# A four-layer adapter chain on eight cores: layer 0's adapter product in 98 rows, a new load order, and the residual folded into 22 weight chunks of layer 2

## The edit

Three things are changed. The first load is cut in two (x and the right half of chunk 0, then the left half), the index table goes on SyncE's queue as the third load, x comes in three pieces, and TensorE starts with the right half of chunk 0, whose diagonal block lies in the left half. The residual of the first 22 chunks of layer 2 (11 pairs) is folded into the weights by GpSimd, and their `keep_input` product is left out; ScalarE waits for the fold there. Layer 0's LoRA and bias are packed by tile: each tile of 128 rows belongs to two batches, so 32 rows of ranks, in three parts (upper x upper, lower x upper, value x lower) and two bias rows make 98 rows, and one product per bank in place of two; the low-rank product stands one chunk earlier.

```diff
+FOLDED_PAIRS = 11
+RANKS = 2 * RANK
+BIAS0 = 3 * RANKS
+ROWS0 = BIAS0 + 2
...
+        def diagonals(pair):
+            at = (FIRST2 + 2 * pair) % KT * P
+            both = raw_chunk(FIRST2 + 2 * pair, 2)
+            return bass.AP(tensor=both.tensor, offset=both.offset + at, ap=[both.ap[0], [FEATS + P, 2], [1, P]])
...
# SyncE
-            sp.dma_start(raw[:, (KT - 2) * TOK:KT * TOK + FEATS], first).then_inc(w_in[0], 16)
+            at = (KT - 2) * TOK
+            sp.dma_start(raw[:, at:at + FEATS], first[:, 0:FEATS]).then_inc(w_in[0], 16)
+            sp.dma_start(raw[:, at + FEATS:at + FEATS + BANK], first[:, FEATS:FEATS + BANK]).then_inc(first_left_in, 16)
+            sp.dma_start(index_in_sb, index).then_inc(index_in, 16)
             load(1)
-            sp.dma_start(x_raw(2, KT), xt).then_inc(x_in, 16)
-            load(*range(2, 10))
-            place_biases(0)
+            load_x(1)
+            load(2)
+            load_x(2)
+            sp.wait_ge(w_in[0], 16)
+            load(3)
+            sp.dma_start(bias_in_sb[:, :], bias).then_inc(bias_in, 16)
+            sp.dma_start(mask_sb[:, :], mask).then_inc(mask_in, 16)
+            load(*range(4, 10))
+            place_bias0()
...
# GpSimd
+            def fold_w2(*pairs):
+                for pair in pairs:
+                    pool.wait_ge(*landed(FIRST2 + 2 * pair))
+                    diag = diagonals(pair)
+                    twice = ident[:, :].unsqueeze(1).to_broadcast([P, 2, P])
+                    nc.gpsimd.tensor_tensor(diag, diag, twice, ALU.add).then_inc(w2_folded, 1)
...
             gather_a(0, 0)
+            fold(1)
             gather_a(0, 1)
-            fold(1)
             gather_a(0, 2)
+            fold(2)
             gather_a(0, 3)
-            fold(2)
+            fold(3)
             gather_b(0)
-            fold(3)
+            fold(4)
             gather_w3(0)
             gather_w3(1)
-            fold(4, 5)
+            fold(5)
...
             load_w2(3)
-            for pair in range(4, PAIRS2):
+            fold_w2(0)
+            load_w2(4)
+            load_w2(5)
+            fold_w2(1)
+            load_w2(6)
+            fold_w2(2)
+            load_w2(7)
+            fold_w2(3, 4)
+            load_w2(8)
+            fold_w2(5, 6)
+            load_w2(9)
+            fold_w2(7)
+            load_w2(10)
+            for pair in range(11, FOLDED_PAIRS + 3):
+                load_w2(pair)
+                fold_w2(pair - 3)
+            for pair in range(FOLDED_PAIRS + 3, PAIRS2):
                 load_w2(pair)
...
# ScalarE
+            def lora_b0():
+                act.wait_ge(lora_b_in[0], 16)
+                for t in range(TILES):
+                    of_tile = b_in[t * RANKS:(t + 1) * RANKS, 0:FEATS]
+                    for first in (t, 1 - t):
+                        nc.scalar.copy(b_all[first * RANKS:(first + 1) * RANKS, t], of_tile).then_inc(tile_b_hi, 1)
...
             take_x(0)
-            weights(1)
+            act.wait_ge(folded, 1)
+            nc.scalar.copy(split_cols(0, HI, 0), raw_chunk(0)[:, landed_cols(0, 0)]).then_inc(w_hi, 1)
             take_x(1)
-            weights(2)
+            weights(1, 2)
             take_x(2)
             weights(3)
             bias_upper()
-            weights(4, 5)
+            weights(4)
             lora_a(0)
-            lora_b(0)
-            weights(6)
+            weights(5)
+            lora_b0()
             move_low(0)
-            weights(7, 8, 9, 10)
+            weights(6, 7, 8, 9, 10)
             lora_a(1)
             take_rows(0)
+            weights(11)
             take_sums()
-            weights(11)
             take_rows(1)
...
# VectorE
+            def lora_b0():
+                for t in range(TILES):
+                    dve.wait_ge(tile_b_hi, 2 * t + 1)
+                    r = slice(t * RANKS, (t + 1) * RANKS)
+                    nc.vector.tensor_tensor(b_all[2 * RANKS:3 * RANKS, t], b_in[r, 0:FEATS], b_all[r, t],
+                                            ALU.subtract).then_inc(tile_b_lo, 1)
...
-            gather_indices()
             first_upper()
             take_x(0)
-            weights(0, 1)
+            first_lower(1)
+            first_lower(0)
+            gather_indices()
+            weights(1)
             take_x(1)
             weights(2)
             take_x(2)
             weights(3)
             bias_lower()
-            weights(4, 5)
+            weights(4)
             lora_a(0)
-            lora_b(0)
+            weights(5)
+            lora_b0()
+            take_low(0)
             weights(6)
-            take_low(0)
+            mix_matrices()
             weights(7, 8)
-            mix_matrices()
             weights(9, 10)
             lora_a(1)
             take_rows(0)
+            weights(11)
             take_sums()
-            weights(11)
             take_rows(1)
...
# TensorE
             def lora0(t):
...
                 for n, cols in enumerate(BANKS):
-                    nc.tensor.matmul(y0_ps(t, n), low_split[0][:, r], b_hi[:, cols], start=False, stop=False)
-                    op = nc.tensor.matmul(y0_ps(t, n), low_ones[0][:, r], b_lo[:, cols], start=False, stop=True)
+                    op = nc.tensor.matmul(y0_ps(t, n), low_tile[0:ROWS0, t], b_all[0:ROWS0, t, cols], start=False, stop=True)
...
             def keep_input(b, k):
+                if (b * KT + k) // 2 < FOLDED_PAIRS:
+                    return
...
             warm_up()
-            for k in range(6):
+            layer0_first()
+            for k in range(1, 5):
                 layer0(k, range(TILES))
             low_products(0, xs)
-            layer0(6, range(TILES))
+            for k in (5, 6):
+                layer0(k, range(TILES))
             layer0(7, (0,))
             lora0(0)
+            layer0(7, (1,))
             sums()
-            layer0(7, (1,))
             lora0(1)
```

More of the change, by code:

```diff
@@ L86, in sem @@
             return ctx.enter_context(nc.semaphore(name))
+        BANKS = [slice(n * BANK, (n + 1) * BANK) for n in range(NB)]
         raw = sb("raw", [P, KT * TOK + RAWS * FEATS], F32)
@@ L107, in build @@
         b_in = sb("b_stage", [LOW, FEATS + 1], F32)
-        b_hi = sb("b_hi", [P, FEATS], F32R)
-        b_lo = sb("b_lo", [P, FEATS], F32R)
+        b_all = sb("b_all", [P, 2, FEATS], F32R)
+        b_hi, b_lo = b_all[:, 0], b_all[:, 1]
         low = sb("low", [LOW, TOK], F32)
-        low_split = [sb(f"low_split{n}", [P, TOK], F32R) for n in range(2)]
-        low_ones = [sb(f"low_ones{n}", [P, TOK], F32R) for n in range(2)]
+        low_tile = sb("low_tile", [P, TILES, P], F32R)
+        low_split = sb("low_split", [P, TOK], F32R)
+        low_ones = sb("low_ones", [P, TOK], F32R)
         mask_sb = sb("mask_sb", [LOW, TOK], F32)
@@ L135, in split, with landed_cols, split_cols, diagonal @@
             return upper[:, chunk % UPPERS] if part == HI else lower[chunk % RAWS][:, :]
+        def landed_cols(chunk, n):
+            return BANKS[n if chunk > 0 else 1 - n]
+        def split_cols(chunk, part, n):
+            return split(chunk, part)[:, BANKS[n] if part == HI else landed_cols(chunk, n)]
+        def diagonal(chunk):
+            at = chunk % KT * P + (BANK if chunk == 0 else 0)
+            return raw_chunk(chunk)[:, at:at + P]
         def x_raw(first_k, end):
@@ L142, in build @@
         w2_single = w2.rearrange("r (h n) -> (r h) n", h=2)
+        def diagonals(pair):
+            at = (FIRST2 + 2 * pair) % KT * P
+            both = raw_chunk(FIRST2 + 2 * pair, 2)
+            return bass.AP(tensor=both.tensor, offset=both.offset + at, ap=[both.ap[0], [FEATS + P, 2], [1, P]])
         index_in, mask_in, bias_in = sem("index_in"), sem("mask_in"), sem("bias_in")
-        x_in = sem("x_in")
+        first_left_in = sem("first_left_in")
+        x_in = [sem(f"x_in{n}") for n in range(1, len(X_PARTS))]
         w_in = [sem(f"w_in{n}") for n in range(FIRST2)]
@@ L232, in load @@
                 for chunk in chunks:
-                    if chunk >= AHEAD:
+                    if chunk > AHEAD:
                         sp.wait_ge(*landed(chunk - AHEAD))
                     sp.dma_start(raw_chunk(chunk), wa[chunk - 1]).then_inc(w_in[chunk], 16)
[L237 to L240, removed]
-                    sp.wait_ge(bias_cut, part + 1)
-                    sp.wait_ge(fills_ready, 3)
-                    sp.dma_start(b_lo[row:row + 1, :].bitcast(F32).rearrange("p (k n) -> p k n", k=KT),
-                                 bias_split[layer * KT:(layer + 1) * KT, part].bitcast(F32)).then_inc(bias_rows, 16)
@@ L246, in _, with place_bias, place_bias0 @@
-            sp.dma_start(raw[:, (KT - 2) * TOK:KT * TOK + FEATS], first).then_inc(w_in[0], 16)
-            load(1)
-            sp.dma_start(x_raw(2, KT), xt).then_inc(x_in, 16)
-            load(*range(2, 10))
-            place_biases(0)
+            def place_bias(to, layer, part):
```

(99 more changed lines are left out.)

52 lines of the change are left out of this document (25 added, 27 removed).

## The program it belongs to

```python
# x: (32, 64, 1024) float32; each layer picks matrices by an id per batch
x = x + (x @ W0.T + bias0 + scale[id0] * ((x @ A0[id0].T) @ B0[id0].T))   # LoRA, rank 16
x = x + (x @ W1.T + bias1 + (x @ A1[id1].T) @ B1[id1].T)                  # LoRA, rank 16
x = x + x @ W2[id2].T                                                     # W2: 8 matrices 1024x1024
x = x + einsum('bct,bcd->bdt', x, W3[id3])                                # W3: 16 matrices 64x64, over rows
```

## The kernel as it stood

| | us |
|---|---|
| median of 3 runs | 111.25 (110.86 to 112.01) |
| the profiled execution's own time | 110.97 |
| its span on the slowest core | 108.8 |
| TensorE matmul busy in the span | 96.1 (88%) |
| VectorE busy | 84.1 (77%) |
| ScalarE busy | 66.0 (61%) |
| GpSimd busy | 50.2 (46%) |

### Profiler output for the unedited kernel

How to read it: one execution, slowest core, us unless ns; L and a number is a source line. 1 busy time by engine, 2 the same in 40 slices (tenths; PEclk the granted TensorE clock), 3 DMA queues, 4 the chain that set the end, 5 groups by cost and what they waited for, 6 DMA issues and landing times.

```text
span 108.8 us, 1490 instructions; the slowest of 8 cores (107.3 to 108.8 us)
## 1 busy us (share of the span) xinstructions
PE 96.1 (88%) x554; PEld 83.7 (77%) x554; DVE 84.1 (77%) x105; ACT 66.0 (61%) x84; POOL 50.2 (46%) x51
## 2 busy tenths in 40 slices
PE   4706998989997798999999999999999999999950
PEld 4605766858884587999999999988888888889930
DVE  5218248559459999999999999449999976699960
ACT  4020528099079265699999334469959807789240
POOL 2017899889918897810302006034777990000000
PEclk9995799999999999999999999999999999999997
DMA  2989999987597999999999981828999999954044
GB/s 45 264 256 277 313 289 277 273 316 197 147 366 267 318 261 405 334 360 319 337 325 362 328 358 45 277 108 271 349 301 322 322 301 360 327 243 101 0 96 96
DMA packets 6118, 28.60 MB, mean 263 GB/s; under 512 B 1032, under 2 KB 1152, under 8 KB 4192
## 3 DMA queue, kind: packets, MB, share of 16 engines
q0 software_dynamic: 2928, 17.89, 49.8%
q1 hardware_dynamic: 2928, 10.51, 31.1%
q10 hardware_dynamic: 256, 0.12, 0.6%
HBM read 27.45 MB, written 1.05 MB: 262 GB/s over the span
## 4 chain that ended last, share of the span: by engine, by line
PE 63%; DVE 12%; POOL 11%; DMA 6%; issue 2%; ACT 2%; DVEq 0%
PE psum L709 29%; PE psum L689 14%; PE psum L693 7%; DMA a_stage<-index 6%; DVE lower L485 6%; PE psum L636 5%; POOL a_stage L265 5%; POOL w_stage L265 3%; PE psum L644 3%; PE psum L716 2%; POOL raw L287 2%; DVE raw L543 1%; PE psum L674 1%; ACT upper L359 1%; PE psum L705 1%
## 5 line engine op out<-in xcount | busy, mean ns | idle before, releaser
L485 DVE TENSOR_TENSOR lower<-raw,upper 128x1024 fp32r<-128x1024 f32 x48 | 57.2, 1240 | 10.9 <-ACT upper L359 10.7
L359 ACT CAST upper<-raw 128x1024 fp32r<-128x1024 f32 x47 | 46.9, 1052 | 14.8 <-POOL raw L287 9.0
L265 POOL DMA_INDIRECT raw<-w,index_sb x17 | 23.7, 1396 | 26.9 <-PE psum L693 21.1
L636 PE MATMUL psum<-upper,xs 128*128 128x512 f32 x64 | 17.8, 421 | 5.3 <-DVE upper L480 4.1
L709 PE MATMUL psum<-upper,xs 128*128 128x512 f32 (+1 forms) x72 | 21.7, 389 | 0.0
L709 PE MATMUL psum<-lower,xs 128*128 128x512 f32 (+1 forms) x72 | 20.6, 372 | 0.0
L636 PEld LDWEIGHTS psum<-upper,xs 128*128 128x128 f32 x64 | 12.7, 205 | 8.9 <-ACT xs L349 4.4
L709 PEld LDWEIGHTS psum<-lower,xs 128*128 128x128 f32 x72 | 12.7, 188 | 2.2
L287 POOL TENSOR_TENSOR raw<-raw,ident_plain 128x128 f32<-128x128 f32 x16 | 9.4, 589 | 9.0 <-DMA raw<-first 6.1
L709 PEld LDWEIGHTS psum<-upper,xs 128*128 128x128 f32 x72 | 10.9, 189 | 1.5
L265 POOL DMA_INDIRECT a_stage<-a,index_sb x8 | 10.7, 1334 | 2.0 <-issue 1.3
(11 more groups left out here) (63 smaller groups left out, 88.7 us busy)
## 6 DMA issues: line engine op xcount, KB each, us to landing
raw<-wa SPq DMA_DIRECT2D x15, 512.0 KB, 7.1
raw<-first SPq DMA_DIRECT2D x1, 768.0 KB, 6.6
raw<-xt SPq DMA_DIRECT2D x1, 768.0 KB, 10.5
out<-raw SPq DMA_DIRECT2D x3, 256.0 KB, 2.9
raw<-w,index_sb POOLq DMA_INDIRECT x17, 11.5
out<-raw SPq DMA_DIRECT2D x2, 128.0 KB, 2.2
a_stage<-a,index_sb POOLq DMA_INDIRECT x8, 6.1
b_lo<-bias_split SPq DMA_DIRECT2D x5, 4.0 KB
```

Source lines behind the costliest of these rows:

```text
L265: return nc.gpsimd.indirect_dma_start(out=to, out_offset=None, in_=table, in_offset=bass.IndirectOffsetOnAxis(ap=index_sb[0:rows_in, colum ...
L359: nc.scalar.copy(split(chunk, HI), raw_chunk(chunk)).then_inc(w_hi, 1)
L485: nc.vector.tensor_tensor(split(chunk, LO), raw_chunk(chunk), split(chunk, HI), ALU.subtract).then_inc(w_lo, 1)
L636: op = nc.tensor.matmul(y0_ps(t, n), xs[:, k, x, t * P:(t + 1) * P], split(k, w)[:, cols], start=k == 0 and (w, x) == (HI, HI), stop=False)
```

## Expected

VectorE was taken to set mixing's start, and TensorE to bound everything from there to the end. Gains of 1.3 us at the start and 1.3 us from the folds, 2.6 in all, took 111.25 to 108.6 us, range 106.3 to 110.6.

## Timing with the edit

Change in run time: +3.2%.

The changed kernel takes 115.77 us (median of 4 runs, 114.13 to 116.06) against 111.28 for the kernel before in the same series; the ratio is 1.032 with a 95% interval of 1.017 to 1.046. It is slower, outside the range forecast.

The account below looks back on a forecast made before the run.

Parts of the forecast that it names:

- Start of mixing: Layer 0, set by VectorE: mixing begins earlier, about 0.8 us gain, up to 2.5, entered in the sum as 1.3 us.
- received in full: Layer 2 on TensorE: 22 `keep_input` products at about 0.06 us save 1.3 us, all gained since GpSimd has idle stretches.
- best case of 2.5: Start of mixing: a gain of up to 2.5 us if the first pieces land early.
- the sum for the start of mixing: VectorE before mixing: starts on the low-rank sums at 29 to 29.5 us, 1.2 us more work behind, about 0.8 us gain.
- Chunk 6: VectorE in layer 0: chunk 6 now lies behind the low-rank sums, costing another 1.2 us.
- one for one: TensorE from mixing's products at 43.66 us on: moving that start, or removing TensorE work behind it, moves the end equally.
- B's four ScalarE casts: ScalarE in layer 0: four passes instead of two, 1.04 us each, all ahead of the copy that releases VectorE.
- the extra VectorE pass: VectorE in layer 0: one more pass over B, about 1.2 us.
- later indices: VectorE at the beginning: indices come behind chunk 0, 1 to 1.5 us later, and the gathers with them.
- the rival: Layer 0: low-rank values 3 us late, TensorE stands before chunk 5, 112.5 us; slower by over 1% given 0.06.

## Afterwards

### Why the prediction was wrong

**What it said.** Start of mixing 1.3 us earlier or so, 1.3 us less of TensorE in layer 2 "received in full", 108.6 us in all. (Its own terms gave 0.8 us for the start; the 1.3 that it added up lies between that and a best case of 2.5 and was not derived.) Measured: 115.77, and 3.2% slower by the ratio.

**The main cause: mixing, and with it layer 2, starts later, because VectorE's order of work sets that start and the change adds to this order.** Layer 2 starts 3.2 us later on the average core (70.66 to 73.81 us), which is nearly the whole loss of 3.5 us (3.2% of 111.3). VectorE shows no wait on any of the eight cores, neither before nor after the change, between taking up the low-rank sums and TensorE's last wait in mixing. And where nothing is folded in layer 2, the average core's span grew by what the start of layer 2 lost: 2.9 and 2.9 us with the folds taken out of the change, 1.8 and 1.8 with the new beginning alone. Two parts of the change carry it, each shown by a kernel that has it or lacks it. The new beginning alone, without packed LoRA and folds, measured 1.018 times the kernel before, and layer 2 started 1.8 us later. The packed LoRA adds 1.2% on top of it (1.029 over 1.018, both without folds), and layer 2 starts another 1.2 us later. Taking it out of the whole change brought 1.032 down to 1.007, which is 2.5% for a start only 1.1 us earlier. So the parts do not simply add up: the folds, worth nothing on the kernel before, were worth 1% with the new beginning (1.018 to 1.007) and nothing again with the packed LoRA. That interaction stays open.

**The step that failed: the sum for the start of mixing.** The prediction took VectorE to begin on the low-rank sums at 29 to 29.5 us and put 1.2 us more work behind them. VectorE began at 31.29 on the slowest core (31.05 before), and at 30.47 on the average one, as before (30.41). TensorE did finish the low-rank products earlier, but ScalarE's copy stood behind four casts of B, and those began 2.0 us later than before (25.7 against 23.7 on the average core), as B was gathered later. On the slowest core B's gather was issued at 18.22 and landed at 26.5, then come 4.26 us of casts. From VectorE's start on the sums to mixing's last wait it is 14.7 us where it was 12.6, so 2.1 us more and not 1.2. Chunk 6 stands there now and makes the way to the first copy of rows 1.4 us longer; this term was in the forecast, at 1.2. The packed values take six short passes, 2.3 us, where three took 1.1; this term the prediction put at nothing, and the three passes ahead of them add 0.2. The last copy of rows, 0.7 us, no longer stands ahead of that wait. Together with 1.0 us more behind the wait (next paragraph) this makes the 3.2 us. With two of the casts moved behind ScalarE's copy, VectorE began on the sums 1.4 us earlier and layer 2 started 1.0 us earlier, so the casts are a part of the cause, not all of it.

**Missed: the place of the sums of W3.** The diff puts VectorE's pass over them behind chunk 11. Mixing of tile 1 needs them, so both its groups now wait there and 16 products stand behind the last wait instead of 8 (28.7 us from that wait to layer 2 instead of 27.7). The change is described by its load order, its folds and its packed LoRA, and this move is in the diff alone; the prediction gives it no term. With the order put back in the kernel that has the new beginning alone, the ratio went from 1.018 to 1.011; the two intervals overlap slightly, so the size is not sharp. What is left of the beginning, 1.1% (0.7 to 1.5), goes with the indices, which are ready 1 to 1.6 us later, and with the gathers behind them. That this is how it costs was read from the traces and not isolated.

**Also missed, but not on the path: the clock.** With longer waits for chunk 6, TensorE's granted clock falls in the middle of layer 0. Windows of core 3, the slowest, in the changed kernel (us, busy of PE, PEld, DVE, ACT, POOL, granted clock, DMA share, GB/s):

```profile
30.00:35.00 5.00, 2.89 (x10) 1.72 (x8) 4.48 (x8) 4.95 (x6) 4.64 (x7) 0.85 0.88 269
35.00:40.00 5.00, 2.86 (x7) 2.15 (x7) 4.84 (x10) 1.66 (x3) 4.57 (x6) 0.50 0.96 261
```

and the second of them in the kernel before:

```profile
35.00:40.00 5.00, 4.34 (x20) 3.35 (x21) 4.94 (x8) 2.28 (x4) 4.44 (x5) 1.00 0.98 288
```

0.50 is 1.2 GHz where 1.00 is 2.4 GHz. TensorE had waited twice for chunk 6, 2.1 us each. The clock fell on four of the eight cores (0.50 to 0.69). It did not set the start of layer 2, as far as the traces show: the chain from the sums to mixing's last wait runs over VectorE throughout, and from ScalarE's copy of the sums to that wait it was 15.3 us on the four cores with the lower clock and 15.0 on the other four. With the folds taken out of the change the clock fell in the same place, to 0.66 to 0.70 on five of eight cores; with two casts moved it fell on all eight. With the new beginning alone it did not fall there; with the packed LoRA undone, and with the beginning and the sums ahead of chunk 11, it fell on one core of eight (0.69 and 0.74). So it comes mostly with the packed LoRA. The Trainium skill, "TensorE: Matmul & The Clock Gate", section "What's actually happening", has the clock at one of two rates, set by how busy TensorE has been; the windows agree, at 0.50 and 1.00.

**"Received in full" failed, though its term was too small.** The 0.06 us per chunk was the short product alone. TensorE's timelines show 1.04 against 0.90 us a chunk, so 22 chunks save about 3 us of TensorE. Yet the kernel before with the folds alone measured 0.998 (0.993 to 1.003). GpSimd issues the gathers of layer 2 too, in order, and a fold now stands between them. Its timeline on the slowest core of the changed kernel (start us, us, engine, line, operation; L338 is the fold):

```profile
84.55 0.95 POOL L310 DMA_INDIRECT raw<-w,index_sb  x1 [0.15 <-issue]
85.53 1.80 POOL L338 TENSOR_TENSOR raw<-raw,ident_plain 128x256 f32<-128x256 f32 x1
87.49 1.76 POOL L310 DMA_INDIRECT raw<-w,index_sb  x1 [0.16 <-issue]
89.26 1.01 POOL L338 TENSOR_TENSOR raw<-raw,ident_plain 128x256 f32<-128x256 f32 x1
90.42 1.76 POOL L310 DMA_INDIRECT raw<-w,index_sb  x1 [0.15 <-issue]
92.45 0.98 POOL L310 DMA_INDIRECT raw<-w,index_sb  x1 [0.27 <-PE psum L823]
93.70 8.87 POOL L310 DMA_INDIRECT raw<-w,index_sb  x1 [0.27 <-issue]
```

and the same gathers in the kernel before:

```profile
80.07 1.68 POOL L265 DMA_INDIRECT raw<-w,index_sb  x1 [0.59 <-PE psum L709]
82.14 1.87 POOL L265 DMA_INDIRECT raw<-w,index_sb  x1 [0.40 <-PE psum L709]
...
85.49 4.26 POOL L265 DMA_INDIRECT raw<-w,index_sb  x1 [0.27 <-issue]
```

Before, a gather left every 2.07 us, paced by TensorE (the releaser in brackets). Now one leaves every 2.94 us and mostly waits for nothing but GpSimd itself. That TensorE needs only 1.8 us a pair no longer helps, and the end waits for the last chunk. With 22 folds on the kernel before, the last gather left 2.6 us later after layer 2's start (16.9 us against 14.3).

This is not the only hold. With 16 folds the last seven gathers (12 chunks) left without a fold between them, and the time was still 111.21 us against 111.34 (four runs, 109.64 to 111.72). There a gather occupied GpSimd for 2.0 us and the next one began every 2.27 us, not every 1.8, and the end hung on a gather's landing on seven of eight cores, 12 to 15 us after its issue, with the DMA engines busy all the time from 80 to 95 us. How much of this each hold costs was not isolated.

The folds also slow VectorE. Its subtraction of a chunk took 1.23 to 1.25 us in the mean, on every core of the four kernels without folds in layer 2 (among them the whole change less the folds), and 1.29 to 1.36 us on every core of the four kernels with 22. That is 3 to 6 us more of VectorE's time in 48 chunks.

The kernel before had little to give. ScalarE's and VectorE's timelines there, the last four chunks:

```profile
96.35 3.90 ACT L359 CAST upper<-raw 128x1024 fp32r<-128x1024 f32 x4 [0.28 <-DMA raw<-w,index_sb]
...
97.79 4.63 DVE L485 TENSOR_TENSOR lower<-raw,upper 128x1024 fp32r<-128x1024 f32 x4
```

VectorE was done with the last of them at 102.4, and TensorE came to it at 103.6. This slack is 1.2 us on the slowest core and 1.2 to 2.5 us over the eight, and it is all that a faster layer 2 could use.

**What held.** Where nothing is folded, a later start of layer 2 did move the end one for one. B's four ScalarE casts, the extra VectorE pass and later indices were named as costs, and the rival told of late low-rank values that stop TensorE ahead of chunk 5, with 112.5 us. TensorE's new wait came at chunk 6, and the forecast weighed all this at 6 in 100.

### What to carry to other kernels

Where an engine's program is in order and full, count what a change adds to that program ahead of each thing that another engine waits for, and not the work saved elsewhere: here eight LoRA products became four on an engine that was waiting. Before crediting a faster stage, read how early its last inputs arrive and who issues them; here 1.2 to 2.5 us of slack capped the gain, whatever the saving. Passes over fewer partitions were not cheaper passes here: packing rows to save a product can double the passes that prepare it.

### What the runs showed of the hardware

- A ScalarE cast of 32x1024 took 1.05 us, the same as 64x1024 and 128x1024; VectorE's subtraction took 1.22 us or more at 32x1024 and 1.21 at 64x1024.
- A product of 128 columns between products of 512 cost 0.13 us, not its own 0.06 (1.04 against 0.90 us a chunk).
- GpSimd's fold of 128x256 took 0.72 to 1.81 us. VectorE's mean subtraction of a chunk rose from 1.24 to 1.35 us on the slowest core (single ones to 1.82) in the changed kernel, and was 1.25 on the same core with the folds of layer 2 taken out. The Trainium skill, "GPSIMD Engine Reference", section "Specifications", has the two engines share their SBUF interfaces, with contention where VectorE has two SBUF inputs, as this subtraction has; the durations agree.
- The issue of the very last gather occupied GpSimd for 6.6 to 8.9 us in the changed kernel, against 2.0 to 6.5 in the kernel before.
